# The relations' stage, pipelined graph by graph, with its sums on TensorE

## What was changed

Every engine's program for the stage is unrolled over the 16 graphs, with a lag of its own for each piece of work (the loops over `k`), in place of the hardware loop over pairs. The experts' results are weighed one on ScalarE and one on VectorE, and added to x on TensorE as three FP32 products with the identity. The three-part split works on a whole graph and relation at once. The neighbours' sum has the mask as the stationary operand and the parts as the moving one, so it comes out token by token; x1 and the bias are added to it in the same PSUM bank as two FP32 products, and nothing is turned back. Buffers go from 4 to 4 or 5 graphs, and PSUM banks are shared out by purpose. GpSimd no longer waits for its sends within the stage; ScalarE waits for them before it reuses a buffer.

```diff
--- before.py
+++ after.py
...
+                def load(b):
+                    if b >= XG:
+                        sp.wait_ge(sum_ps, b - XG + 1)
+                    sp.dma_start(xg[:, b % XG], tiled(x1_d, b)).then_inc(x_in[b % XG], 16)
+                    q.load(sp, b % XG, b)
+
+                def load_adj(b):
+                    if b >= XG:
+                        sp.wait_ge(masks, b - XG + 1)
+                    sp.dma_start(aT[:, b % XG], adjT_d[b]).then_inc(a_in[b % XG], 16)
+
+                def store(b):
+                    sp.wait_ge(x2_sb, b + 1)
+                    sp.dma_start(tiled(x2_d, b), x2[:, b % XG]).then_inc(x2_out[b % XG], 16)
+
+                load(0)
+                load(1)
                 sp.dma_start(wr[:].rearrange("p (r o) -> p r o", r=R_), weight.rearrange("r d o -> d r o")).then_inc(weights_in, 16)
-                sp.dma_start(bc[:], bias.rearrange("(p a) -> p a", a=1), allow_slow_non_contiguous=True).then_inc(weights_in, 16)
...
+                for k in range(B + LAST):
+                    if live(k + XG):
+                        load(k + XG)
+                    if live(k + 2):
+                        load_adj(k + 2)
+                    if live(k - 3):
+                        store(k - 3)
                 places.sp_zero(sp)
-                for h in range(WAYS):
-                    sp.wait_ge(x2_out[h], 16 * (QUADS + 1))
+                for h in range(XG):
+                    sp.wait_ge(x2_out[h], 16 * len(range(h, B, XG)))
+                for h in range(XO):
+                    sp.wait_ge(sent[h], SENDS * len(range(h, B, XO)))
...
-                    pipeline(pool, step)
-
-                pool.sem_inc(parts_sb, NT)
+                    def low(b):
+                        for j in range(kinds):
+                            pool.wait_ge(mid_sb, kinds * b + j + 1)
+                            nc.gpsimd.tensor_tensor(part[:, b % 2, j, 2].rearrange("p t d -> p (t d)"), rest[:, b % 2, j],
+                                                    part[:, b % 2, j, 1].rearrange("p t d -> p (t d)"), ALU.subtract).then_inc(low_sb, 1)
+
+                    def send(b):
+                        pool.wait_ge(slots, b + 1)
+                        for k in range(2):
+                            for t in range(NT):
+                                nc.gpsimd.indirect_dma_start(xs_d, bass.IndirectOffsetOnAxis(slot_i[:, b % XO, k, t:t + 1], 0),
+                                                             xo[:, b % XO, t], None).then_inc(sent[b % XO], 16)
+
+                    for k in range(B + LAST):
+                        if live(k):
+                            low(k)
+                        if live(k - 3):
+                            send(k - 3)
+
                 by_kinds(pool, program)
...
-                                act.wait_ge(r.gone, second.graph(h, 1))
-                                n2.act_apply(act, second.pair, x1[:, h], xo[:, h, :, 0:D], h, xo_ready)
-
-                    pipeline(act, step)
+                    def first(b):
+                        act.wait_ge(weighed, 1)
+                        act.wait_ge(q.came[b % XG], 32 * (b // XG + 1))
+                        for t in range(NT):
+                            at = q.y[:, b % XG, 0, t]
+                            ins = nc.scalar.activation(at, at, ACT.Copy, scale=q.w[:, b * NT + t, 0:1])
+                        ins.then_inc(first_ready, 1)
+
+                    def rooted(n, b):
+                        act.wait_ge(var_ready[n], b + 1)
+                        nc.scalar.activation(std[n][:, b % 2], mv[n][:, b % 2, :, 1], ACT.Sqrt, bias=eps_var[:], scale=4.0).then_inc(std_ready[n], 1)
+
+                    def normal(n, b, src, dst, done):
+                        act.wait_ge(inv_ready[n], b + 1)
+                        for t in range(NT):
+                            ins = nc.scalar.activation(dst[:, t], src[:, t], ACT.Identity, bias=minus[n][:, b % 2, t:t + 1], scale=inv[n][:, b % 2, t:t + 1])
+                        ins.then_inc(done, 1)
+
+                    def x_turned(b):
+                        act.wait_ge(xT_ps, b + 1)
+                        nc.scalar.copy(xT[:, b % 2], turn[:]).then_inc(xT_sb, 1)
+
+                    def high(b):
+                        for j in range(kinds):
+                            n = kinds * b + j
+                            act.wait_ge(xw_ps, n + 1)
+                            nc.scalar.copy(part[:, b % 2, j, 0].rearrange("p t d -> p (t d)"), xw[n % 2][:]).then_inc(high_sb, 1)
+
+                    def middle(b):
+                        for j in range(kinds):
+                            act.wait_ge(rest_sb, kinds * b + j + 1)
+                            nc.scalar.copy(part[:, b % 2, j, 1].rearrange("p t d -> p (t d)"), rest[:, b % 2, j]).then_inc(mid_sb, 1)
+
+                    def x_sum(b):
+                        act.wait_ge(sum_ps, b + 1)
+                        nc.scalar.copy(x1[:, b % XG].rearrange("p t d -> p (t d)"), sums[b % 2][:]).then_inc(x1_sb, 1)
+
+                    def x_new(b):
+                        act.wait_ge(near_ps, b + 1)
+                        if b >= XG:
+                            act.wait_ge(x2_out[b % XG], 16 * (b // XG))
+                        nc.scalar.copy(x2[:, b % XG].rearrange("p t d -> p (t d)"), near[b % 2][:]).then_inc(x2_sb, 1)
+
+                    def x_hat(b):
+                        if b >= XO:
+                            act.wait_ge(sent[b % XO], SENDS * (b // XO))
+                        nc.scalar.copy(xo[:, b % XO, :, D], token[:, b])
+                        normal(1, b, x2[:, b % XG], xo[:, b % XO, :, 0:D], xo_ready)
+
+                    def xo_turned(b):
+                        act.wait_ge(xoT_ps, b + 1)
+                        if b >= 2:
+                            act.wait_ge(lg_ps, b - 1)
+                        nc.scalar.copy(xoT[:, b % 2], turn[:]).then_inc(xoT_sb, 1)
+
+                    for k in range(B + LAST):
+                        if live(k - 5):
+                            xo_turned(k - 5)
+                        if live(k - 1):
+                            x_sum(k - 1)
+                        if live(k - 2):
+                            x_turned(k - 2)
+                        if live(k - 4):
+                            rooted(1, k - 4)
+                        if live(k):
+                            first(k)
+                        if k == 0:
+                            act.wait_ge(consts, 11)
+                        if live(k - 1):
+                            rooted(0, k - 1)
+                        if live(k - 2):
+                            high(k - 2)
+                        if live(k - 4):
+                            x_hat(k - 4)
+                        if live(k - 1):
+                            normal(0, k - 1, x1[:, (k - 1) % XG], xn[:, (k - 1) % 2], xn_ready)
+                        if live(k - 2):
+                            middle(k - 2)
+                        if live(k - 3):
+                            x_new(k - 3)
 
...
-                    places.dve_tables(dve, pipeline(dve, step), base)
+                    own = Own(dve, dve_own, 0, 0)
+
+                    def second(b):
+                        dve.wait_ge(q.came[b % XG], 32 * (b // XG + 1))
+                        at = q.y[:, b % XG, 1]
+                        v.tensor_tensor(at, at, q.w[:, b * NT:(b + 1) * NT, 1:2].broadcast_to([P, NT, D]), ALU.mult).then_inc(second_ready, 1)
+
+                    def spread(n, b, src):
...
+
+                    def open_masks(b):
+                        dve.wait_ge(a_in[b % XG], 16 * (b // XG + 1))
+                        for j in range(kinds):
+                            ins = v.tensor_scalar(mask[:, b % 2, j], aT[:, b % XG], float(j + 1), None, ALU.is_equal)
+                            own.done(ins) if j < kinds - 1 else ins.then_inc(masks, 1)
+
+                    def choose(b):
+                        h = b % 2
+                        dve.wait_ge(lg_ps, b + 1)
+                        own.done(v.tensor_tensor(lg[:, h], small[:, h, 0, 0:NT * E_].rearrange("p (t e) -> p t e", t=NT), wide(gb[:], [P, NT, E_]), ALU.add))
+                        own.wait()
+                        for t in range(NT):
+                            own.done(v.max(top[:, b * NT + t], lg[:, h, t]))
+                        own.wait()
...
+                        v.tensor_copy(slot_i[:, b % XO], slot[:]).then_inc(slots, 1)
+
+                    for k in range(B + LAST):
+                        if live(k - 6):
+                            places_of(k - 6)
+                        if live(k):
+                            second(k)
+                        if live(k - 4):
+                            new_stats(k - 4)
+                        if live(k - 1):
+                            x_stats(k - 1)
+                        if live(k - 4):
+                            inverse(1, k - 4)
+                        if live(k - 1):
```

(181 more changed lines are left out.)

204 lines of the change are left out of this document (64 added, 140 removed).

## The program it belongs to

```python
x = x + _L0_ffn_ref(_layernorm(x), ...)            # two experts' results per token, weighed
x = x + _L1_gnn_ref(_layernorm(x), L1_gnn_adj, adj, L1_gnn_weight, L1_gnn_bias)
x = x + _L1_ffn_ref(_layernorm(x), ...)            # routes each token to two of eight experts

def _L1_gnn_ref(x, adj, relation, weight, bias):   # relation is adj here, 4 weights
    rel_ids = jnp.arange(1, weight.shape[0] + 1, dtype=relation.dtype)
    masks = (relation[None] == rel_ids[:, None, None, None]).astype(x.dtype)
    h = jnp.einsum('rbnm,bmd->rbnd', masks, x)
    y = jnp.einsum('rbnd,rdo->bno', h, weight)
    return y + bias
```

## Where the time went without the edit

| | |
|---|---|
| time, median of 3 runs | 1814.09 us (1813.95 to 1816.36) |
| profiled execution, its own time | 1820.39 us |
| its span in the profile | 1818.3 us |
| share of the span that is busy | TensorE 76%, VectorE 67%, GpSimd 56%, ScalarE 55% |
| relations' stage, first instruction | 1130.1 us |

### One profiled run, no edit

One profiled execution on the slowest core, in us unless ns is written; L12 is line 12 of the kernel. 1 busy time (PEld: TensorE's weight loads), 2 busy tenths in 40 slices (PEclk: granted clock), 3 DMA queues, 4 the chain that ended last, 5 costly groups with the idle time before them and its releaser, 6 DMA issues. The chain is left out here.

```text
span 1818.3 us, 30556 instructions
## 1 busy us (share of the span) xinstructions
PE 1381.3 (76%) x8001; PEld 833.9 (46%) x8013; DVE 1210.0 (67%) x4318; ACT 998.2 (55%) x1933; POOL 1012.7 (56%) x977
## 2 busy tenths in 40 slices
PE   2899999999999499997187872365766169999920
PEld 1343343343343268776165551243443147777720
DVE  5777777777775258997277763576665247777737
ACT  2377776776776267675166552344443047878720
POOL 5666757767630316777367776135556616667640
PEclk7599999999999799998599997576666579999975
DMA  7767667676751424432466652634421247667639
GB/s 207 203 195 209 180 202 226 192 235 210 200 166 36 139 87 134 136 90 71 156 191 198 205 187 75 188 100 128 141 72 61 103 181 236 225 233 235 218 106 292
DMA packets 214193, 302.35 MB, mean 166 GB/s; under 512 B 24241, under 2 KB 132529, under 8 KB 209073
## 3 DMA queue, kind: packets, MB, share of 16 engines
q1 hardware_dynamic: 188320, 244.02, 44.5%
q0 software_dynamic: 24064, 56.47, 9.5%
q10 hardware_dynamic: 1680, 0.41, 0.1%
HBM read 186.39 MB, written 114.15 MB: 165 GB/s over the span
## 5 line engine op out<-in xcount | busy, mean ns | idle before, releaser
L1657 POOL DMA_INDIRECT y_d<-e_ys,e_goal x312 | 336.9, 1080 | 201.5 <-DVE e_ys L1725 120.6
L549 DVE CUSTOM_DVE_ANT_0 a_junk<-a_s,a_nm 128x512 bf16<-128x512 f32 x512 | 333.9, 687 | 144.1 <-PE a_s L653 143.5
L464 ACT ACTIVATE a_pt<-a_s 128x512 f32<-128x512 f32 x512 | 277.4, 596 | 158.0 <-PE a_s L674 157.5
L1764 ACT ACTIVATE e_h_high<-e_ps_h,e_pack 128x512 fp32r<-128x512 f32 x234 | 163.6, 699 | 90.0 <-PE e_ps_h L1801 89.9
L1709 DVE TENSOR_TENSOR e_h_low<-e_h_full,e_h_high 128x512 fp32r<-128x512 f32 x234 | 161.5, 690 | 75.0 <-ACT e_h_full L1765 75.0
L653 PE MATMUL a_s<-a_ks,a_qs 48*128 48x512 f32 x512 | 191.6, 580 | 9.1 <-DVE a_parts L568 3.1
L1765 ACT ACTIVATE e_h_full<-e_ps_h,e_pack 128x512 f32<-128x512 f32 x234 | 164.1, 701 | 0.0
L1218 POOL DMA_INDIRECT xs_d<-f_xo,f_slot_i x128 | 124.4, 972 | 71.2 <-DVE f_slot_i L1448 36.2
L828 POOL DMA_INDIRECT xs_d<-g_xo,g_rslot_i x128 | 124.4, 972 | 48.7 <-issue 44.9
L684 PE MATMUL a_ps_c<-a_pt,a_va 128*32 128x512 f32 x1024 | 136.5, 604 | 0.0
L674 PE MATMUL a_s<-a_nm,a_eye_less 64*128 64x512 bf16 x512 | 130.8, 391 | 0.9
(11 more groups left out here) (302 smaller groups left out, 3208.9 us busy)
## 6 DMA issues: line engine op xcount, KB each, us to landing
e_pack<-split_d SPq DMA_DIRECT2D x39, 1026.5 KB, 5.5
qk_d<-a_parts SPq DMA_DIRECT2D x96, 256.0 KB, 3.5
e_xs<-xs_d SPq DMA_DIRECT2D x78, 260.0 KB
e_pack<-split_d SPq DMA_DIRECT2D x39, 513.5 KB, 3.7
a_adj_i<-adj SPq DMA_DIRECT2D x16, 1024.0 KB, 8.8
a_qs<-qk_d SPq DMA_DIRECT2D x64, 192.0 KB, 4.1
a_ks<-qk_d SPq DMA_DIRECT2D x64, 192.0 KB, 5.1
adjT_d<-a_adjT SPq DMA_DIRECT2D x16, 512.0 KB, 6.3
```

Of the source, the lines that this page charges most:

```text
L464: nc.scalar.activation(pt[:, m], s2[hh][:], ACT.Exp).then_inc(exp_done, 1)
L549: nc.vector.tensor_tensor_reduce(out=junk[:, n % 4], in0=s1[bank["scores", u, j]][:], in1=mask_of(u // GROUPS)[:, qt], scale=1.0, scalar=- ...
L1657: g.indirect_dma_start(y_d, bass.IndirectOffsetOnAxis(goal[:, h, t:t + 1], 0), ys[:, h, t], None).then_inc(y_out[h], 16)
L1764: nc.scalar.activation(h_high[:, h, f], ps_h[n % 4][:], func, bias=bias)
```

## Measured

Change in run time: -4.7%.

The changed kernel takes 1730.24 us (median of 4 runs, 1729.08 to 1733.79) against 1815.22 us for the kernel before on the same chip: a ratio of 0.953 (95% interval 0.951 to 0.954), 85 us less. The profiled execution spans 1727.1 us, 91.2 less than before.

The account below looks back on a forecast made before the run. With hand-overs prepared a step ahead, the fullest engine was to set the step: first send near 1195 us, sixteen steps of 13.5 us, finish near 1407, 40 us less than 1447. Forecast 1775 us, between 1742 and 1814.

Parts of the forecast that it names:

- A chain of hand-overs bounds the stage: Relations' stage before the change: no engine full, short hand-overs between four engines, pair by pair, set 16.7 us a graph.
- Then the fullest engine sets the step: Relations' stage with staggered graphs: GpSimd 11.5 us a graph, VectorE about 11, TensorE 11 at 2.4 GHz or 20 at 1.2.
- I take 13.5 us a graph: Step assumed for the changed relations' stage: sixteen steps of 13.5 us, a little shorter at the end, finishing near 1407.
- Sixteen more sends end near 1447: End of the relations' stage before the change: GpSimd's last sixteen sends at 1.27 us each, stage about 317 us from 1130.
- Filling costs more: Start of the changed relations' stage: six lags put GpSimd's first send near 1195 us.
- VectorE ... about 11 us remain: VectorE in the changed relations' stage: loses eight weighted sums and the add, leaving about 11 us a graph.
- What follows the stage stays as it is: Rest of the kernel after the relations' stage: no change in time.
- TensorE stays at 1.2 GHz, a step takes 20 us: Strongest way to be slower: relations' stage 375 us, kernel about 1870 us; chance of slower 0.12.

## Looking back

### Why the prediction was right in direction and too small

The forecast was 1775 us, 40 less than before; the change brought 1730, 85 less. What the change did is break the chain of hand-overs (results of one engine that the next one stands waiting for), so that GpSimd became the limit. Before, four engines took turns in line, pair by pair, and none was full: VectorE was busy 68% of the steady stretch, GpSimd 57%, or 72% with the 0.30 us of issue ahead of each send. A graph took 16.7 us. With lags that let GpSimd find its inputs ready, it runs back to back, and a graph takes 11.24 us. The stage became 87.5 us shorter, the kernel 85 us: from GpSimd's first send to its last it takes 178.7 us in place of 235.5, and the first send comes 58.2 us into the stage in place of 86.7.

That the lags matter most rests on two runs. The changed kernel's own instructions, in an order with short lags (in each step the first part of one graph, the neighbours' sum of the graph before it and the routing of the one before that, with the weighing and summing into x a step ahead), took 1845 us: 115 us more than in their own order, and 1.6% slower than the kernel before. The new lags with the old sums on VectorE, the old narrow parts and the old wait for sends took 1771 us, 2.5% faster. Together they gave 4.7%. There are limits to this. The short-lag order handed over graph by graph where the kernel before handed over pairs. The neighbours' sum stayed token by token in both, and so did the unrolled program and the added buffers. The kernel before's own instructions under new lags, or the new ones in pairs, were not run.

Point by point:

- **"A chain of hand-overs bounds the stage": right.** The prediction read it from engines that are all part idle. The short-lag order showed it again: the very instructions of the 11.24 us step took 19.6 us a step, with GpSimd idle 8.5 us of it.
- **"Then the fullest engine sets the step": right, and it is GpSimd.** The prediction put GpSimd at 11.5 us a graph; the trace shows 11.24 us, with the subtraction at 1.165 us where 1.3 was put. A second subtraction for each graph made the step 1.11 us longer and the kernel 16 us slower. Taking the bias product, some 1 us a graph, off TensorE left the step at 11.2 us.
- **"I take 13.5 us a graph": the step that failed.** The prediction had both engines' sums about right, GpSimd 11.5 us and TensorE 11 us at 2.4 GHz, and then left them for a middle value toward TensorE's 20 us at 1.2 GHz, as the granted clock had been 0.73. But 0.73 was read where TensorE was busy 61% of the time. In the new steady stretch TensorE was busy 95% of the time and its clock was granted in full, 1.00, so its work took about 10.7 us and stayed under GpSimd's. The Trainium skill ("TensorE: Matmul & The Clock Gate", What's actually happening) says that the throttled state is the default and activity releases it; these stretches agree, with 0.73 at 61% busy, 1.00 at 95%, and 0.76 at 71% in the short-lag order. Sixteen times 2.26 us too many are 36 us, 32 with the 4 us that the forecast took off at the end. The filling was put 7 us too long and the kernel before's ending 6 us too early, and that makes the 45 us by which the forecast gain of 40 fell short.
- **"Sixteen more sends end near 1447": 6 us short.** The last of them started at 1452.3. GpSimd had idled 3.8 us until earlier sends had landed, made one of the sixteen, and then idled 4.8 us, for nothing that the profile shows. The changed kernel has neither stop. With GpSimd waiting for each graph's sends again the changed kernel was 34 us slower. The Trainium skill ("DMA: Bandwidth & Descriptors", Anatomy of one DMA — SWDGE (gpsimd) path) puts most of a DMA's fixed cost into the confirmation that its data has landed; the 1.4 to 3.9 us that GpSimd idled in that run are a wait for landing, but do not show what it consists of.
- **"Filling costs more": wrong, though near in size.** The first send was put at 65 us into the stage and came at 58. But in the kernel before it had come at 86.7 us, after the subtractions of six graphs in place of four. So the filling became shorter, and 28.5 us of the gain lie there.
- **"VectorE ... about 11 us remain": too much, without effect.** It was busy 11.4 us a graph before, 2.8 of them with the eight weighted sums at 348 ns, and 8.9 us a graph after.
- **"What follows the stage stays as it is": right.** From the first load of the second experts to the end it took 357.8 us before and 358.0 after.
- **"TensorE stays at 1.2 GHz, a step takes 20 us" as the way to be slower: it did not happen here.** Steps of that length came from hand-overs in line, in the short-lag order, at a clock of 0.76. (65 us of filling and sixteen steps of 20 make 385 us; the prediction had 375.)

The parts by themselves, undone one at a time under the new lags: by the difference of the ratios, sums back on VectorE cost 11 us (17 by the medians), the split in narrow pieces 4 us (8 by the medians), waiting for each graph's sends 34 us. The first of these did not come from VectorE becoming full: without the three products TensorE waited up to 2.0 us at a time for ScalarE, and its clock was 0.76.

### What to carry to other kernels

Where every engine of a stage is part idle, add up each engine's own work per item: the largest sum is the step that an order with enough lag can reach (11.24 us here), and here lag was worth more than cheaper instructions (1845 us with cheaper work and short lags, 1771 us with longer lags and most of the old work). It need not be reached: with the sums back on VectorE GpSimd's own work was the same, and the step 12.6 us. Take TensorE's sum at the full clock if the new order will keep it dense, not at the mean clock of the kernel that stalls, and read the clock in the trace after. Once one engine runs back to back, each of its waits and instructions counts almost in full: 16 us for one subtraction more a graph, 34 us for the wait for landed sends.

### What was not expected of the hardware

- Work taken from TensorE did not always shorten its time. With the sums moved back to VectorE its granted clock in the steady stretch was 0.76 in place of 1.00, and its busy time a graph 10.9 us in place of 10.7, with three FP32 products of 512 columns less. TensorE was busy 86% of that stretch and idled at most 2.0 us at a time; the same 48 products took 2.85 us in one step and 4.43 in the next. What lowered the clock there was not isolated.
- Forty-eight BF16 products of 128 columns with as many weight loads took 2.85 us, twelve of 512 columns 2.76 us, both at the full clock: here a new stationary operand for each 128 columns cost 0.09 us over the 48.
- On GpSimd four subtractions of 128 columns in a row took 1.57 us, one of 512 columns 1.165 us; the single ones of the kernel before showed 0.42 us and more each.
- An indirect send of 128 rows holds GpSimd for 0.96 us, and 0.30 us pass before the next. The Trainium skill ("DMA: Bandwidth & Descriptors", SWDGE vs HWDGE vs iDMA) says that the descriptors of a DMA issued from GpSimd are computed on its own cores. What GpSimd does in the 0.96 us no run here shows; but its own time for eight sends, 10.1 of the 11.24 us, and not their landing, sets the stage's step.
